# Positions of the weight preparation, and the order of down and heads' products in the bank rotation

## The diff under test

The positions of the weights' sums (96 tiles), of the slabs' rounding and of the down tiles' rounding change, as do those of the three means; and in the bank rotation a token tile's down product stands ahead of its heads' product, with VectorE adding them in that order.

| | before | after |
|---|---|---|
| sums of tiles 0 to 31 | 156, every 3.75 | 72, every 3.2 |
| sums of tiles 32 to 95 | 277 and 508, every 7.3 | 178 and 372, every 6 |
| slabs | 283 and 516, every 14.6 | 186 and 380, every 12 |
| down tiles | 746, every 2.8 | 576, every 5.8 |

```diff
-WO_G = [[pos_of(wd_at(tc) + 36 * n + 3) for n in range(2)] for tc in range(NTC)]
-DOWN_G = [[pos_of(wd_at(tc) + 36 * n + 35) for n in range(2)] for tc in range(NTC)]
+WO_G = [[pos_of(wd_at(tc) + 36 * n + 35) for n in range(2)] for tc in range(NTC)]
+DOWN_G = [[pos_of(wd_at(tc) + 36 * n + 31) for n in range(2)] for tc in range(NTC)]
...
-MEAN_G = (277, 508, 740)
+MEAN_G = (180, 374, 568)
...
 def abs_at(j):
     if j < 32:
-        return 156 + (15 * j) // 4
-    return 277 + (73 * (j - 32)) // 10 if j < 64 else 508 + (73 * (j - 64)) // 10
-
-
-SLAB_G = [283 + (146 * s) // 10 if s < 16 else 516 + (146 * (s - 16)) // 10 for s in range(32)]
+        return 72 + (32 * j) // 10
+    return 178 + 6 * (j - 32) if j < 64 else 372 + 6 * (j - 64)
+
+
+SLAB_G = [186 + 12 * s if s < 16 else 380 + 12 * (s - 16) for s in range(32)]
...
 def wd_tern_at(i):
-    return 746 + (28 * i) // 10
+    return 576 + (58 * i) // 10
...
-WD_LOAD = by_position((742 + 2 * i if i < 3 else wd_tern_at(i - 3) + 4, i) for i in range(32))
+WD_LOAD = by_position((568 + 2 * i if i < 3 else wd_tern_at(i - 3) + 4, i) for i in range(32))
...
-SLAB_LOAD = by_position((200 + i if i < 2 else SLAB_G[i - 2] + 8, i) for i in range(32))
+SLAB_LOAD = by_position((168 + i if i < 2 else SLAB_G[i - 2] + 8, i) for i in range(32))
...
-STORED = [DOWN_G[tc][1] + 3 for tc in range(NTC)]
+STORED = [WO_G[tc][1] + 3 for tc in range(NTC)]
...
                         for n in range(2):
-                            bank_wait(wo_use(t, n))
-                            pe.wait_ge(*(d_ul if t < NW else d_ut).at(t))
-                            for j in range(4):
...
                             bank_wait(down_use(t, n))
                             pe.wait_ge(*d_ht.at(t))
                             for ic in range(32):
...
+                            bank_wait(heads_use(t, n))
+                            pe.wait_ge(*(d_ul if t < NW else d_ut).at(t))
+                            for j in range(4):
...
             def plus_heads(tc, n):
                 ve.wait_ge(*p_wo.at((tc, n)))
-                ve.wait_ge(*d_yl.at(tc))
+                ve.wait_ge(*v_y1.at((tc, n)))
...
             def plus_down(tc, n):
                 ve.wait_ge(*p_down.at((tc, n)))
-                ve.wait_ge(*v_y1.at((tc, n)))
+                ve.wait_ge(*d_yl.at(tc))
```

More of the change, by code:

```diff
@@ L207 @@
 AFTER_DOWN = by_position((DOWN_G[tc][n] + 1, (tc, n)) for tc in range(NTC) for n in range(2))
-STORED = [DOWN_G[tc][1] + 3 for tc in range(NTC)]
-Y_LOAD = by_position((WO_G[tc][0] - 14 if tc in (0, NTC - 1) else max(WO_G[tc][0] - 14, STORED[tc - 1] + 4), tc)
+STORED = [WO_G[tc][1] + 3 for tc in range(NTC)]
+Y_LOAD = by_position((WO_G[tc][0] - 17 if tc in (0, NTC - 1) else max(WO_G[tc][0] - 17, STORED[tc - 1] + 4), tc)
                      for tc in range(NTC))
@@ L467, in up_use, with down_use, heads_use @@
             return use_of[False, u]
-        def wo_use(tc, n):
+        def down_use(tc, n):
             return use_of[True, (tc, n)]
-        def down_use(tc, n):
+        def heads_use(tc, n):
             return use_of[False, (tc, n)]
@@ L801, in token_products @@
                                     m.then_inc(*p_down.up((t, n)))
+                                yield
+                            bank_wait(heads_use(t, n))
+                            pe.wait_ge(*(d_ul if t < NW else d_ut).at(t))
+                            for j in range(4):
+                                m = pe.matmul(fbank(heads_use(t, n)), uto[:, j * 128:(j + 1) * 128],
+                                              mcat[:, j * D + n * 512: j * D + (n + 1) * 512],
+                                              start=(j == 0), stop=(j == 3))
+                                if j == 3:
+                                    m.then_inc(*p_wo.up((t, n)))
                                 yield
@@ L1033, in plus_heads @@
                 ve.wait_ge(*p_wo.at((tc, n)))
-                ve.wait_ge(*d_yl.at(tc))
-                ve.tensor_tensor(yb(tc)[:, n * 512:(n + 1) * 512], fbank(wo_use(tc, n)), yb(tc)[:, n * 512:(n + 1) * 512],
-                                 op=ALU.add).then_inc(*v_y1.up((tc, n)))
+                ve.wait_ge(*v_y1.at((tc, n)))
+                ve.tensor_tensor(yb(tc)[:, n * 512:(n + 1) * 512], fbank(heads_use(tc, n)), yb(tc)[:, n * 512:(n + 1) * 512],
+                                 op=ALU.add).then_inc(*v_y2.up((tc, n)))
             def plus_down(tc, n):
                 ve.wait_ge(*p_down.at((tc, n)))
-                ve.wait_ge(*v_y1.at((tc, n)))
+                ve.wait_ge(*d_yl.at(tc))
                 ve.wait_ge(*v_own.at(("sd", tc)))
@@ L1043, in plus_down @@
                                         yb(tc)[:, n * 512:(n + 1) * 512], op0=ALU.mult, op1=ALU.add).then_inc(
-                    *v_y2.up((tc, n)))
+                    *v_y1.up((tc, n)))
             for g in range(FIRST, POS):
@@ L1075, in vector_program @@
                     inner(u)
+                for tc, n in AFTER_DOWN.get(g, []):
+                    plus_down(tc, n)
                 for tc, n in AFTER_WO.get(g, []):
                     plus_heads(tc, n)
-                for tc, n in AFTER_DOWN.get(g, []):
-                    plus_down(tc, n)
         def scalar_program(ac):
```

## What the kernel has to compute

```python
q = (x @ Wq.T).reshape(b, t, 8, 256)
kv_latent = x @ Wkv_down.T                    # 64 wide
k = (kv_latent @ Wk_up.T).reshape(b, t, 8, 256)
v = (kv_latent @ Wv_up.T).reshape(b, t, 8, 256)
attn = softmax(einsum('bqhd,bkhd->bhqk', q, k) * 256 ** -0.5)
out = einsum('bhqk,bkhd->bqhd', attn, v).reshape(b, t, 2048) @ Wo.T
...
def _weight_quant(w):                         # ternary weights
    scale = 1.0 / clip(mean(abs(w)), 1e-05)
    return clip(round(w * scale), -1.0, 1.0) / scale
def _act_quant(x):                            # 8 bits a row
    scale = 127.0 / clip(max(abs(x), axis=-1), 1e-05)
    return clip(round(x * scale), -128.0, 127.0) / scale
ffn = bitlinear(silu(bitlinear(x, w_gate)) * bitlinear(x, w_up), w_down)   # inner width 4096
```

## Baseline

| | kernel before |
|---|---|
| median of 3 runs | 2777.84 us |
| the profiled execution's own time | 2765.72 us |
| span in the profile, slowest core | 2764.2 us (cores 2742.1 to 2764.2) |
| TensorE busy | 2442.7 us, 88% |
| VectorE busy | 2059.7 us, 75% |
| ScalarE busy | 1545.4 us, 56% |
| GpSimd busy | 1087.6 us, 39% |
| mean granted TensorE clock, dies 0 and 1 | 0.966, 0.969 |

### One profiled run, no edit

The page is one execution under the profiler, slowest core; times in us unless marked ns, Lnnn a source line. Parts: engine busy times, 40 slices in busy tenths (PEclk is TensorE's granted clock), DMA queues, the critical chain, the costliest instruction groups (busy, mean ns, idle before and its releaser), DMA issues.

```text
span 2764.2 us, 54496 instructions; the slowest of 8 cores (2742.1 to 2764.2 us)
## 1 busy us (share of the span) xinstructions
PE 2442.7 (88%) x15822; PEld 1059.9 (38%) x15942; DVE 2059.7 (75%) x2864; ACT 1545.4 (56%) x2325; POOL 1087.6 (39%) x1441
## 2 busy tenths in 40 slices
PE   4698889898848998999999999899999999999998
PEld 2233222222313444444444444444444444444443
DVE  5854798999637777777778777777877877787753
ACT  4366888888835555555555555555555555555510
POOL 6211056676872333333333333333333333333331
PEclk9799999999969999999999999999999999999999
DMA  8543766666566877777778777887877877889732
GB/s 219 126 75 100 199 178 194 201 206 198 162 161 119 155 144 138 146 147 150 151 153 154 141 143 143 139 153 149 157 145 145 146 139 142 161 148 161 142 79 62
DMA packets 933950, 412.67 MB, mean 149 GB/s; under 512 B 887680, under 2 KB 888832, under 8 KB 929568
## 3 DMA queue, kind: packets, MB, share of 16 engines
q1 hardware_dynamic: 901168, 306.53, 57.8%
q0 software_dynamic: 32496, 102.64, 13.4%
HBM read 180.52 MB, written 24.82 MB: 74 GB/s over the span
## 4 chain that ended last, share of the span: by engine, by line
PE 48%; DVE 19%; issue 14%; POOL 8%; ACT 7%; DMA 3%; DVEq 1%; ACTq 0%; POOLq 0%; another core or an unknown queue 0%; SPq 0%
PE psF L797 9%; PE psF L762 9%; PE psF L773 9%; DVE smf L954 7%; PE psF L821 4%; PE psF L860 4%; DVE smf L896 3%; PE psF L834 3%; ACT ptb L1169 3%; PE psF L847 3%; PE psF L685 3%; POOL stg L1396 2%; PE psF L660 2%; POOL stg L1398 2%; ACT stg L1196 2%
## 5 line engine op out<-in xcount | busy, mean ns | idle before, releaser
L1169 ACT ACTIVATE ptb<-psF,smf 128x1024 bf16<-128x1024 f32 x640 | 702.2, 1113 | 654.5 <-DVE smf L954 647.3
L954 DVE TENSOR_REDUCE smf<-psF 128x1 f32<-128x1024 f32 x640 | 751.6, 1216 | 103.7 <-PE psF L860 102.6
L896 DVE TENSOR_REDUCE smf<-psF 128x2 f32<-128x1024 f32 x384 | 457.2, 1218 | 116.1 <-PE psF L685 112.0
L773 PE MATMUL psF<-w,xr 128*128 128x512 fp8e4 x2048 | 524.8, 382 | 11.8 <-DVE stg L997 11.8
L762 PE MATMUL psF<-w,xr 128*128 128x512 fp8e4 x2048 | 526.9, 382 | 3.3 <-DVE stg L1008 3.1
L797 PE MATMUL psF<-w,stg 128*128 128x512 fp8e4 x1984 | 491.8, 387 | 27.1 <-DVE stg L997 27.1
L1214 ACT ACTIVATE ptb<-psF 128x512 bf16<-128x512 f32 x768 | 417.1, 606 | 120.5 <-PE psF L821 110.6
L1366 POOL TENSOR_TENSOR osb<-osb,smf 128x260 f32<-128x260 f32 x160 | 98.9, 618 | 636.2 <-ACT osb L1183 631.6
L821 PE MATMUL psF<-tb,lat_b 65*128 65x512 bf16 (+1 forms) x747 | 291.9, 394 | 43.6 <-ACT ptb L1214 41.3
L847 PEld LDWEIGHTS psF<-latv_b,tb 128*128 128x128 bf16 x5120 | 245.0, 99 | 158.7 <-issue 13.1
L997 DVE SCALAR_TENSOR_TENSOR stg<-stg,psF 128x512 f32<-128x512 f32 x256 | 174.9, 683 | 163.6 <-ACT stg L1196 163.0
(11 more groups left out here) (109 smaller groups left out, 2147.9 us busy)
## 6 DMA issues: line engine op xcount, KB each, us to landing
stg<-WdT SPq DMA_DIRECT2D x64, 512.0 KB, 5.0
xr<-x POOLq DMA_DIRECT2D x33, 512.0 KB, 5.6
stg<-x SPq DMA_DIRECT2D x32, 512.0 KB, 7.1
stg<-WgT SPq DMA_DIRECT2D x32, 512.0 KB, 4.8
stg<-WgT POOLq DMA_DIRECT2D x16, 1024.0 KB, 6.7
stg<-WuT SPq DMA_DIRECT2D x32, 512.0 KB, 5.0
stg<-WuT POOLq DMA_DIRECT2D x16, 1024.0 KB, 6.9
stg<-x POOLq DMA_DIRECT2D x31, 512.0 KB, 6.2
```

Source lines behind the costliest of these rows:

```text
L773: m = pe.matmul(fbank(up_use(u)), xqT[tc % 2][:, dc * 128:(dc + 1) * 128], wu8[:, dc * NI + isl * 512: dc * NI + (isl + 1) * 512], start=( ...
L896: ve.tensor_reduce(mx[n % 2].rearrange("pp (x c) -> pp c x", c=8)[:, c, j * 2: j * 2 + 2], bank(slot_bank["s1", k1], 2).rearrange("pp (h k ...
L954: ve.tensor_reduce(negu[:, v % 32:v % 32 + 1], bank(slot_bank["unit", v], 2), axis=AX.X, op=ALU.max, negate=True).then_inc(*v_unit.up(v))
L1169: ac.activation(pr[r % 3][:, o:o + 1024], bank(slot_bank["unit", v], 2), AF.Exp, bias=negu[:, v % 32:v % 32 + 1]).then_inc(*a_unit.up(v))
```

## Measured

Change in run time: -1.5%.

| | before | after |
|---|---|---|
| median of 4 runs of each | 2802.41 us | 2738.12 us (lowest 2728.01) |
| the profiled execution's own time | 2765.72 us | 2740.74 us |
| span in the profile, slowest core | 2764.2 us | 2739.2 us (cores 2717.6 to 2739.2) |
| busy: TensorE, VectorE, ScalarE, GpSimd | 2442.7, 2059.7, 1545.4, 1087.6 us | 2453.8, 2059.3, 1551.4, 1084.1 us |
| mean granted clock, dies 0 and 1 | 0.966, 0.969 | 0.975, 0.973 |

The ratio of the times is 0.9847, with a 95% interval of 0.9828 to 0.9866: 1.5% faster. The medians of all runs differ by more, since they hold runs in which one die was granted a lower clock; the ratio leaves those out. It stands for some 42 us.

A forecast was written before the change was run, and what follows sets the result against it. The prediction took VectorE to pace the attention stage and GpSimd its end. Its terms summed as 2778 - 53 - 4 + 10 + 5 - 20 = 2716 us, range 2692 to 2750 us.

The forecast's parts named there:

- the end of the stage: Attention stage's end, paced by GpSimd: rounding down weights every 5.8 positions brings about 53 us back.
- the first sums: First 32 weight sums fall where TensorE is the limit and cost nothing; another 5 us may go to traffic.
- the bank order: Long stage: down products no longer wait 27.1 us for the gate value; other waits take part back, 20 us gained.
- The 4 us, for the clock: End of the attention stage: some 4 us more gained because the granted clock no longer falls to 0.68.
- The denser slabs: Slabs every 12 instead of 14.6 positions load VectorE by 0.02 to 0.03 us over 380 positions, costing 10 us.
- The way to no gain that the prediction named: GpSimd stalls VectorE 3 us for each of 16 slabs, bank wait only moves: about 2765 us; within 2% 0.37.

## Review

### Why the prediction was half right

The prediction was 2716 us (range 2692 to 2750) with 0.6 for a gain of over 2%; measured are 2738 us and a ratio of 0.9847 (0.9828 to 0.9866), 1.5% faster. The direction and the main cause were right. The size was not: the end of the stage, the first sums and the bank order were each taken for too much gain, by some 8, 14 and 17 us. Together that is about the difference between the 62 us forecast and the 25 us between the two profiled executions.

**The main cause: the GpSimd backlog at the end of the first stage.** Before, 32 down tiles were scheduled one every 2.8 positions, GpSimd needed about 3 us for each, and VectorE, ScalarE and TensorE, which walk their programs in order, stood behind it: VectorE waited 64.6 us for the tiles, TensorE 34.9 us at once. With a tile every 5.8 positions the stretch from position 740 to the first unit of the second stage fell from 109.1 to 60.1 us. The prediction took 53 + 4 us for it; 49 were measured. The 4 us, for the clock, were counted twice: the 53 came from the rate of a stretch at full clock, so the slow clock was already in them. GpSimd's 3 us were in part made by the pile-up itself. Where VectorE was already copying a finished tile when GpSimd began its first pass over the next, that pass took a median of 1.62 us (178 passes over all cores of the kernel before); with no copy beside it, it took 1.12 us (all 73). By an estimate from these two, a tile would have taken about 2.5 us without the overlap, still more than its 2.1 us of schedule. In the change 45 of the 256 passes began so. Core 0, kernel before, one such place (start us, duration us):

```profile
756.82 0.69 DVE L943 TENSOR_SCALAR w<-stg 128x1024 fp8e4<-128x1024 f32 x1 [2.29 <-POOL stg L1317]
756.88 1.62 POOL L1315 TENSOR_SCALAR stg<-stg,smf 128x1024 f32<-128x1024 f32 x1 [0.17 <-POOL stg L1317]
```

With the down tiles alone put back to their old positions the kernel took 1.0002 (0.9983 to 1.002) of the time before: the whole gain hangs on them, and the stretch was back at 111.4 us. The return of the granted clock was right too: it was 0.68 and 0.76 from 760 to 840 us before and 0.91 and 1.00 after.

The Trainium skill, in Perfetto Trace Analysis, section Optimization Strategy, says that where the most-contended engine changes over time, interleaving the regimes can help. This case's trace agrees with that: GpSimd was busy 32 to 33 of every 40 us from 680 to 800 us, and with its tiles spread over a stretch where VectorE is the limit those 109.1 us became 60.1.

**The first 32 sums: this step failed.** The prediction said that at positions 72 to 178 they fall where TensorE is the limit and cost nothing, with 5 us for traffic. The stretch from position 72 to 200 took 169.7 us instead of 150.5: 19 us. With the sums' work left out it took 160.7, without their loads 165.9, without both 155.3. So it is the engines' own passes (10.6 us alone) and the transfers (5.4 us alone), 14.4 us together, each from one execution; 4.8 us more over the kernel before were not taken apart. What was wrong is the step from TensorE being the limit to other engines' work being free: TensorE's product needs a bank that ScalarE empties in program order, and a pass of 1.06 us put ahead of that is a delay even though ScalarE is busy only 71% of the time. TensorE's waits for such a bank were 5.4 us in the kernel before, 16.3 in the change and 7.6 with both the loads and the sums' work left out (core 5, 140 to 300 us). The transfers act, as far as the waits show it, through the queries' stores: with the weight loads beside them (193 GB/s instead of 91) the median store on core 5 landed after 5.2 us instead of 2.3, and the two buffers no longer always covered that: ScalarE waited 3.2 us for stores, where it had waited for none. With the loads kept and the sums' work left out it waited 5.7 us for them, close to the 5.4 us that the loads cost there. The Trainium skill, in DMA: Bandwidth & Descriptors, section Issuing engines are not separate DMA queues, states that transfers of all issuing engines interleave on the same 16 DMA engines; the trace agrees, as the stores are issued by GpSimd and the loads by SyncE.

**The bank order: this step failed.** The prediction gave 20 us for a wait of 27.1 us that would vanish. It did vanish, and from the second stage's first maximum to its last the time fell by 5.6 us (1805.1 to 1799.5), while what follows grew by 2.3 us (128.9 to 131.2). With the new order alone the kernel made a ratio of 0.9991 (0.996 to 1.0023), no difference that can be measured. On core 5 the wait of 25.9 us was replaced by 20.2 us more of waiting for the exponentials that free the score products' banks (46.1 to 66.3 us). TensorE came earlier to a place where it is held by the chain of maximum and exponential. That the wait would move was named in the prediction, but to the next gate product: there it stayed at 2 us (2.1 and 1.8), and at the up product at 10.6 us.

**The denser slabs** were given 10 us. By the prediction's own figures (one copy of 1 us per 12 instead of per 14.6 positions, over 94%, 380 positions) it is 0.016 us a position and 6 us, not 0.02 to 0.03 and 10. From position 200 to 576 the profiles differ by 10.8 us, but this is not firm: the kernel with the order alone, whose first stage is that of before, took 304.4 us there, and with the positions alone 308.1 us, 3.7 us more on the same chip. The way to no gain that the prediction named, GpSimd falling behind in the slabs while the bank wait only moves, hardly came in its first half: VectorE waited 17.8 us for the slabs in the change and 8.7 us before (core 5). Its time, 2765 us, was 48 us on top of 2716 us and kept the 20 us of gain for the bank order; with the bank wait only moved it would have been 2784 us.

**The down tiles' own work in their new place** was left out of the sum. They cost 13 us from position 576 to 740 (110.8 us without them, 124.2 with them in the kernel with the positions alone, same chip; 8 us by the whole change's profile): VectorE, already the limit, is busy 39.8 of the 40 us from 680 to 720 us in the change. Set against the kernel before, that cost is hidden, as slabs stood in that stretch before.

The sum's slips nearly cancel, and that is luck: 280 products at 170 in 40 us take 66 us and not 68, so 54 us for the end of the stage instead of 53, no 4 us for the clock and 6 instead of 10 us for the slabs give 2715 us.

Counted by the two profiled executions the change gives 25 us, by the ratio 42. The gap is of the size of the scatter between executions of one kernel: the kernel before took 2765.72 us when it was profiled and 2772.3 and 2777.84 us in the executions that the ratio has, the change 2740.74 us when it was profiled, the longest of its three. The first stage of the same plan differed by 11 to 16 us between profiled executions (from position 72 to the first unit 677 us before and 693 us with the order alone, 656 us in the whole change and 667 us with the positions alone). With the order alone (0.9991) and the positions alone (0.9906) the product of the ratios is 0.9897, about 29 us, and nothing here says which is nearer.

### What to carry to other kernels

Spread a burst of work that is slower than its schedule before looking at smaller things: here 32 tiles at 3 us, scheduled at 2 us, held every engine, because each waits in program order. Before calling work free since it stands on an engine that isn't the limit, ask what that engine does next for the one that is, and how deep the buffers between them are. A wait for a buffer that vanishes is worth only what the next wait in the row leaves of it; sum the limiting engine's waits over all releasers before and after (here 112 and 106 us, on one core), not the one that was removed.

### What the runs showed of the hardware that was not expected

The store of 128 KB of queries took 2.1 to 3.3 us to land beside 84 to 91 GB/s of traffic (three kernels) and 4.9 to 5.2 us beside 193 to 194 GB/s (two kernels; medians of core 5). With the weight loads gone and the sums kept, two cores of one die were granted about 0.8 of the full clock from 140 to 300 us, though their TensorE was busy 32 to 38 of 40 us, while their neighbours were at 0.96 to 1.00; one execution doesn't say why. After position 768, where VectorE has no more maxima to take, it is busy 7.4 of 40 us while ScalarE is at 36.9: so VectorE had room for down tiles there, and it was GpSimd's rate that spoiled them; a plan that spaces them at GpSimd's rate in that place was not run. GpSimd's first pass over a down tile took a median of 1.62 us where VectorE's copy of the tile before was already running and 1.12 us with no such copy beside it (kernel before); in the change, where the copies were seldom already running, it was 1.19 and 1.12 us.
